# Expert weights loaded in quarters of every second row, four quarters under way, landings counted on one semaphore

### What is the reference?

```python
phi_n = phi * rsqrt(sum(phi**2, axis=0, keepdims=True) + EPS_NORM)
logits = einsum('bmd,npd->bmnp', x, phi_n)
D = softmax(logits, axis=1)                          # over the tokens
C = softmax(logits.reshape(bsz, m, n * p), axis=-1)  # over all slots
Xs = einsum('bmd,bmnp->bnpd', x, D)
hdn = _layernorm(Xs, ln_g[:, None, :], ln_b[:, None, :])
hdn = einsum('bnpd,ndh->bnph', hdn, w1) + b1[:, None, :]   # w1: 64 x 192 x 384
hdn = gelu(hdn, approximate=False)
Ys = einsum('bnph,nhd->bnpd', hdn, w2) + b2[:, None, :]    # w2: 64 x 384 x 192
Y = einsum('bsd,bms->bmd', Ys.reshape(bsz, n * p, d), C)
```

### What does the change do?

A load is cut into four parts: by the expert parity index (2) and by every second of the 128 rows (2), so that a part is 64 rows of one 4608-byte run each. Four parts are under way instead of two whole loads. The parts use eight semaphores in turn. When SyncE, ahead of issuing a part, has waited for the last part of the load before, it adds one to a common semaphore `landed`. TensorE waits for `landed` to reach the place of its load in the list `LOADS`, which repeats the order in which SyncE issues. After the last load SyncE waits for its four parts and counts it, before the output stores.

```diff
@@ up_bias
-                for j in halves_in(i):
-                    pe.wait_ge(weights.w1_in[j % RING1], 16 * (j // RING1 + 1))
+                pe.wait_ge(weights.landed, in_order(1, halves_in(i)))
@@ down
-                for j in halves_in(i):
-                    pe.wait_ge(weights.w2_in[j % RING2], 16 * (j // RING2 + 1))
+                pe.wait_ge(weights.landed, in_order(2, halves_in(i)))
@@ SyncE, after the last load
+            last_landed(sp, weights)
             for t in range(QT):
                 store(sp, stored, 0, t)
@@ Weights.__init__
-        self.landings = []
-        self.w1_in = [a.sem(f"w1_in{j}") for j in range(RING1)]
-        self.w2_in = [a.sem(f"w2_in{j}") for j in range(RING2)]
+        self.started = 0
+        self.part_in = [a.sem(f"part_in{q}") for q in range(2 * PARTS)]
+        self.landed = a.sem("landed")
@@ helpers
-UNDER_WAY = 2
-def behind_landed(eng, w, landed, value):
-    if len(w.landings) >= UNDER_WAY:
-        eng.wait_ge(*w.landings[-UNDER_WAY])
-    w.landings.append((landed, value))
+PARTS = 4
+LOADS = [(k, j) for j in range(EARLY + 1) for k in (1, 2)] \
+    + [(k, j) for j in range(EARLY + 1, EARLY + 3) for k in (1, 2)] \
+    + [(1, j) for j in (8, 9, 7, 10, 11)] + [(2, 7), (2, 8), (1, 12), (1, 13), (2, 9), (2, 10), (1, 14), (1, 15)] \
+    + [(2, j) for j in range(11, HALVES)]
+def in_order(k, js):
+    return max(LOADS.index((k, j)) for j in js if j < HALVES) + 1
+def load(eng, w, k, j):
+    assert LOADS[w.started // PARTS] == (k, j)
+    dst, src = (w.w1s[j % RING1], w.w1[j]) if k == 1 else (w.w2s[j % RING2], w.w2[j])
+    for q in range(PARTS):
+        behind_landed(eng, w)
+        r = slice(q % 2, P, 2)
+        eng.dma_start(dst[r, q // 2, :], src[r, q // 2, :]).then_inc(w.part_in[w.started % (2 * PARTS)], 16)
+        w.started += 1
+def behind_landed(eng, w):
+    n = w.started - PARTS
+    if n >= 0:
+        eng.wait_ge(w.part_in[n % (2 * PARTS)], 16 * (n // (2 * PARTS) + 1))
+        if n % PARTS == PARTS - 1:
+            eng.sem_inc(w.landed, 1)
+def last_landed(eng, w):
+    for _ in range(PARTS):
+        behind_landed(eng, w)
+        w.started += 1
 def load_w1(eng, w, j):
-    behind_landed(eng, w, w.w1_in[j % RING1], 16 * (j // RING1 + 1))
-    eng.dma_start(w.w1s[j % RING1], w.w1[j]).then_inc(w.w1_in[j % RING1], 16)
+    load(eng, w, 1, j)
 def load_w2(eng, w, j):
-    behind_landed(eng, w, w.w2_in[j % RING2], 16 * (j // RING2 + 1))
-    eng.dma_start(w.w2s[j % RING2], w.w2[j]).then_inc(w.w2_in[j % RING2], 16)
+    load(eng, w, 2, j)
```

### Where does the old version spend its time?

One profiled execution on the slowest core, in us unless ns is written; L12 is line 12 of the kernel. 1 busy time (PEld: TensorE's weight loads), 2 busy tenths in 40 slices (PEclk: granted clock), 3 DMA queues, 4 the chain that ended last, 5 costly groups with the idle time before them and its releaser, 6 DMA issues.

```text
span 284.9 us, 7096 instructions; the slowest of 8 cores (278.1 to 284.9 us)
## 1 busy us (share of the span) xinstructions
PE 253.0 (89%) x2695; PEld 191.8 (67%) x2695; DVE 133.8 (47%) x345; ACT 102.2 (36%) x224; POOL 52.1 (18%) x95
## 2 busy tenths in 40 slices
PE   7998989999989888899899899989756998899963
PEld 3688967877657676656895798975535565656762
DVE  6438426677586673225582458775200211111133
ACT  2213067641665615653246665452010110110100
POOL 7101110000017661000240001235120321200000
PEclk9999999999999999999999999999979799799999
DMA  5695012000000000000399998869989999999202
GB/s 107 79 149 155 1 29 57 0 0 2 2 2 0 3 0 2 0 2 1 116 335 290 316 300 298 274 244 297 329 271 328 308 319 310 311 308 293 85 2 71
DMA packets 14226, 42.75 MB, mean 150 GB/s; under 512 B 1301, under 2 KB 5930, under 8 KB 14194
## 3 DMA queue, kind: packets, MB, share of 16 engines
q1 hardware_dynamic: 13564, 41.90, 48.3%
q10 hardware_dynamic: 630, 0.40, 0.7%
HBM read 41.80 MB, written 0.50 MB: 148 GB/s over the span
## 4 chain that ended last, share of the span: by engine, by line
PE 40%; issue 5%; DVE 4%; ACT 1%; DVEq 0%; ACTq 0%
PE di_sbank L1560 7%; PE di_mbank L1510 6%; PE di_sbank L1476 6%; PE di_vbank L1576 5%; PE di_sbank L1541 3%; PE di_sbank L532 3%; PE di_sbank L1462 2%; PE di_sbank L1964 2%; PE di_sbank L1510 1%; DVE all_lg L1849 1%; PE di_vbank L1489 1%; PE di_mbank L1964 1%; PE di_sbank L1494 1%; PE di_sbank L1424 1%; PE di_mbank L1494 1%
## 5 line engine op out<-in xcount | busy, mean ns | idle before, releaser
L1102 DVE TENSOR_REDUCE at_mx<-at_vbank 128x1 f32<-128x326 f32 (+2 forms) x44 | 22.3, 554 | 8.5 <-PE at_vbank L724 8.5
L1849 DVE COPY all_lg<-di_sbank 128x384 f32<-128x384 f32 x16 | 8.9, 557 | 29.3 <-PE di_sbank L1541 29.3
L1576 PE MATMUL di_vbank<-ys,e2s 128*128 128x193 f32 (+1 forms) x96 | 19.6, 344 | 2.7 <-DVE ys L1853 2.7
L1853 DVE COPY_PREDICATED ys<-all_second,di_sbank 128x192 f32<-128x192 int32 x16 | 5.1, 372 | 34.8 <-ACT ys L1715 34.8
L1715 ACT COPY ys<-di_sbank 128x192 f32<-128x192 f32 x16 | 4.3, 323 | 46.0 <-PE di_sbank L1560 46.0
L1576 PEld LDWEIGHTS di_vbank<-ys,e2s 128*128 128x128 f32 (+1 forms) x96 | 16.0, 191 | 3.7 <-issue 3.2
L1560 PE MATMUL di_sbank<-wt_w,all_lg 64*32 64x192 f32 x480 | 14.6, 326 | 3.6 <-issue 2.8
L958 ACT CAST at_qT<-at_sbank 128x384 fp32r<-128x384 f32 x24 | 10.6, 494 | 17.1 <-PE at_sbank L687 17.1
L1707 ACT ACTIVATE hid<-di_mbank 128x384 f32<-128x384 f32 x8 | 3.9, 491 | 29.4 <-PE di_sbank L1510 29.4
L1560 PEld LDWEIGHTS di_sbank<-wt_w,all_lg 64*32 64x32 f32 x480 | 10.2, 105 | 5.1 <-issue 4.5
L1541 PEld LDWEIGHTS di_sbank<-all_ident,hid 128*128 128x128 f32 x48 | 8.0, 228 | 8.0 <-issue 7.9
(11 more groups left out here) (299 smaller groups left out, 625.4 us busy)
## 6 DMA issues: line engine op xcount, KB each, us to landing
wt_w<-in_L_ffn_w_dram SPq DMA_DIRECT2D x18, 1152.0 KB, 7.7
late<-in_L_ffn_w_dram SPq DMA_DIRECT2D x6, 1152.0 KB, 7.5
after_phi<-in_L_ffn_w_dram SPq DMA_DIRECT2D x4, 1152.0 KB, 7.3
all_lg<-in_L_ffn_w_dram SPq DMA_DIRECT2D x2, 1152.0 KB, 7.7
w1last<-in_L_ffn_w_dram SPq DMA_DIRECT2D x2, 1152.0 KB, 8.5
pt_img<-in_x_dram SPq DMA_DIRECT2D x6, 196.0 KB, 7.5
phi_in<-in_L_ffn_phi_dram SPq DMA_DIRECT2D x1, 768.0 KB, 7.0
pt_pw_a<-in_L_tok_proj_w_dram SPq DMA_DIRECT2D x1, 216.0 KB, 3.0
```

What stands on the lines that cost most here:

```text
L1102: dve.tensor_reduce(mx[u][:, t, h0:h0 + 2 * n - 1:2], o[:, 0:n * keys].rearrange("p (n k) -> p n k", n=n), AX.X, ALU.max).then_inc(v_freed, 1)
L1576: mm = pe.matmul(cbank[t][0:r, b * (D + 1):(b + 1) * (D + 1)], e2s[b][:, i, t * P:t * P + r], ys[:, b, i % YS, :], start=(i == 0 and b == ...
L1849: dve.tensor_copy(hT[:, DT * half:DT * half + DT, :], tbank[:, 0:HID].rearrange("p (t c) -> p t c", t=DT)).then_inc(t_read, 1)
```

### What were the times without the change?

| | |
|---|---|
| time, median of 2 runs | 284.12 us (283.58 to 284.65) |
| profiled execution, its own time | 286.47 us |
| span of its slowest core (core 1) | 284.9 us |
| spans of the eight cores | 278.1 to 284.9 us |
| TensorE busy, slowest core | 253.0 us (89%) |
| VectorE / ScalarE / GpSimd busy | 133.8 / 102.2 / 52.1 us |
| HBM read | 41.80 MB |
| median from issue to landing, a load of 1152 KB | 7.3 to 8.5 us |

### What was expected?

The prediction took TensorE to set the end of the expert stage, with the gain capped by the weights: 7 us gained less 2 us of slower loading, about 5 us, giving 279 us, range 274 to 287.

### What happened to the run time?

New time over old: 1.069, so slower.

The changed kernel takes 304.77 us (median of 11 runs, 303.68 to 310.13) against 284.94 us (10 runs, 282.81 to 286.71) for the kernel before beside it. The ratio is 1.069, 95% interval 1.065 to 1.073: about 20 us slower. The spans of its cores are 297.5 to 302.5 us, those of before 278.1 to 284.9 us, so every core is slower and not the slowest alone.

The account below looks back on a forecast made before the run.

Parts of the forecast that it names:

- faster: Whole kernel: time falls by over 2%; chance 0.41.
- same: Whole kernel: time stays within 2%; chance 0.44.
- slower: Whole kernel: time rises by over 2%; chance 0.15.
- the term for the rate: Weight loading: four quarters just cover the 5.4 us landing latency, costing perhaps 1 or 2% of 128 us, 1 to 2 us.
- The cap: End of weight loading: at an unchanged loading rate only about 7 us can be gained before TensorE meets the last weights.
- The way to the slow side: Weight loading: queues run dry between quarters, loading slows 8% (10 us), TensorE waits 3 us, gaps stay; about 288 us.
- The gain that was hoped for: Expert matmuls on TensorE: halving the queued bytes shrinks or removes idle gaps from late instructions, up to 8 to 11 us.
- not a wait for weights: Expert stage: TensorE's three long idle times, 8.2 us together, come after weight semaphores were passed, read as late instructions.
- counting by SyncE time to spare: Weight loading: counting on SyncE delays a count until the next load is issued, with several us to spare.

### Why was the prediction wrong?

It forecast 279 us, 274 to 287, with "faster" and "same" far ahead of "slower"; it came out at 304.77 us.

**The main cause: too few bytes under way.** The kernel before kept two whole loads, 2.36 MB, in the queues. The change keeps four quarters, 1.18 MB, and each quarter needs 4.4 us from issue to landing, so at most 1.18 MB / 4.4 us = 268 GB/s can come in; 255 did, where the kernel before had 309, and the share of time in which the DMA engines had work fell from 0.96 to 0.83. When six quarters instead of four were let under way and nothing else of the change was altered, the time fell from 304.77 to 283.23 us, the level of the kernel before (ratio 0.999). With three under way it rose to 324.53 us. That quarters of every second row are slow in themselves is ruled out: with eight of them under way, as many bytes as two whole loads, 326 GB/s came in.

**The step that failed** is the term for the rate: "four quarters should just cover that latency, at perhaps 1 or 2% of the 128 us of loading, 1 to 2 us". The weights took from 139.4 to 291.3 us, 152 us instead of 128: a loss of 24 us. The latency meant was that of a whole load: when two were issued into idle queues, the first landed 5.4 us later. By that number itself the four quarters do not cover it, since at 309 GB/s their 1.18 MB last 3.8 us. A quarter took less than 5.4 us to land, 4.4, but it also lies in line behind the three issued before it, while all eight cores load; how the 4.4 us divide was not measured. To keep 309 GB/s with 1.18 MB under way, a quarter would have had to land in 3.8 us; three under way already took 3.7, and four took 4.4. The 7.7 us of a whole load before said nothing on this: with two loads in full queues that figure is mostly waiting in line (2.36 MB / 309 GB/s = 7.6 us), so halving the bytes shortens it only until the part that is not waiting shows.

The Trainium skill (DMA: Bandwidth & Descriptors, Anatomy of one DMA) gives a fixed cost of about 2.0 us for a DMA, mostly the completion, measured on another path of issue, and the bytes over 436 GB/s. By that page a quarter alone would be an estimated 2.7 us; no run here had one alone, and with three under way it took 3.7 us. The Trainium skill (the same page, Bandwidth) also advises transfers of at least 1 MiB; here 288 KB pieces ran at 326 GB/s with eight under way, so size alone is not the measure.

**The cap was right in kind and turned against the forecast.** The prediction said that only about 7 us lie between the landing of the last load (about 267 us) and the last `down` (274.23 us). A loss of 24 us in loading uses up those 7 and leaves 17; the last `down` starts 17.3 us later. The way to the slow side that the prediction thought strongest was the right mechanism, the queues running dry, but it was priced at 10 us of loading time and 3 us of waiting; these came to 24 and 21.8 us.

**The gain that was hoped for.** The prediction read the idle times in the middle of matmul groups, 8.8 us on the slowest core before, as instructions that arrive late behind the queued weights. In the changed kernel they are 2.5 us, so 6.3 us did come back; but TensorE stood 21.8 us for weights in the same stretch, and its busy time grew by 2.0 us (253.0 to 255.0) while its mean granted clock fell from 0.982 to 0.957. 21.8 less 6.3 plus 2.0 is 17.5 us, and the spans differ by 17.6. That these idle times are instructions that arrive late is borne out by the traces (last section). How much of the 6.3 us is due to the shorter queues stays open: an engine that waits several us for weights also gives its instructions time to arrive. Among runs in which TensorE hardly waits for weights, these idle times are 7.8 us per core with eight quarters under way, 4.8 with six, 5.4 with the two whole loads of before and 4.3 with two whole loads and the new counting (means of the eight cores, one execution each). Eight quarters and two whole loads are the same bytes, so bytes in the queues alone do not set them.

**What TensorE lost before was "not a wait for weights"**: that held for the slowest core but not for all. On core 2 the kernel before waited for a load (total us, times, longest):

```profile
PE di_sbank L1560 <- DMA after_phi<-in_L_ffn_w_dram: 4.0, 1, 4.0
```

Five of the eight cores had such waits, 1.3 to 4.2 us in all. So on most cores weights were already at the limit before, and the 7 us of room on the slowest core held for its last load alone.

**What held:** the prediction gave counting by SyncE time to spare. With whole loads, two under way, and this counting as the only change, the kernel took 285.03 us, a ratio of 0.998 (0.993 to 1.003) to the kernel before.

### What carries over to other kernels?

A limit on DMAs under way is a limit on the rate: bytes under way divided by the time from issue to landing. Before lowering it, compare that quotient with the rate the stage needs, and do not take the landing time from a trace with full queues, where most of it is waiting in line; let the DMA share, which fell from 0.96 to 0.83 here, be the first thing looked at. Smaller pieces are harmless if their number grows with them: six quarters, 1.77 MB, did what two whole loads did, four did not, five were not tried, and eight cost 1.6%.

### What did the runs show of the hardware?

- The landing time of a 288 KB load falls by less than the queue does: 6.9, 5.5, 4.4 and 3.7 us with 8, 6, 4 and 3 under way. The bound by bytes under way over landing time was 4 to 5% above the measured rate in the runs with three and four quarters and with two halves, so SyncE's answer to a landing costs little beside it.
- With the same 1.18 MB allowed under way, two halves brought 237 GB/s and four quarters 255, and the halves made the kernel 13 us slower. With finer pieces less is missing from the queues while one landing is answered; that this makes the difference is argued, not shown.
- More under way than fills the engines did not help: eight quarters loaded at 326 GB/s and six at 314, and yet eight was 1.6% slower than the kernel before (0.7 to 2.5%), with 7.8 us instead of 4.8 us of idle time of TensorE per core that no semaphore releases.
- These idle times are instructions that arrive late. The page of either kernel has a queue that loads instructions (packets, MB, share of 16 engines):

```profile
q8 instruction: 22, 0.36, 0.5%
```

  The timeline of TensorE in the kernel before shows where the longest idle time of its slowest core, 3.24 us, ends (start us, us, what):

```profile
210.30 0.84 PE L1510 MATMUL di_sbank<-after_phi,di_xr 64*32 64x384 f32 x1 [3.24 <-issue]
```

  On that core packets of this queue start at 207.87, 217.77 and 241.00 us and take 0.9 us each, and TensorE goes on at 210.30, 220.11 and 243.39 us, 1.4 to 1.5 us behind the end of each. It is the same in the other traces: from 188 us on, the seven profiled kernels have 128 such idle times of 0.4 us or more on their 56 cores, and every one ends 0.75 to 1.6 us behind the end of an instruction packet, where only about a tenth of the time lies so close behind one. A packet takes about 1 us with any number of weight loads under way, so it starts late. Whether the weights in the queues hold its start back was not tested.
- The 22 packets are about 16 KB each. The Trainium skill (Runtime: NRT & Kernel Launch, Instruction fetch mechanics) says that instructions come in blocks of 16 KiB, with which these packets agree, and that the cost of a block is mostly hidden; on the slowest core before, 8.8 us were not, up to 3.24 us at a time.
